# Attention values on four 32-column tiles of TensorE, in one lump for each half of the heads

**Profile.** How to read it: one execution, slowest core, us unless ns; L and a number is a source line. 1 busy time by engine, 2 the same in 40 slices (tenths; PEclk the granted TensorE clock), 3 DMA queues, 4 the chain that set the end, 5 groups by cost and what they waited for, 6 DMA issues and landing times.

```text
span 169.9 us, 2316 instructions
## 1 busy us (share of the span) xinstructions
PE 144.7 (85%) x714; PEld 105.8 (62%) x714; DVE 129.5 (76%) x364; ACT 77.9 (46%) x131; POOL 41.3 (24%) x63
## 2 busy tenths in 40 slices
PE   0079976499998999879896899999899989999993
PEld 0055744386765667446562556578688869888892
DVE  4895999399697769946999569439998996995651
ACT  3124789713579473883618574761212122222120
POOL 7619871526502000500313041200002200200000
PEclk9999995559999999999999999999999999999999
DMA  4890214100042003300000000000000010010011
GB/s 116 239 214 2 32 46 108 31 0 4 22 101 64 0 4 93 93 0 2 2 0 4 0 0 0 0 0 0 4 2 0 0 64 4 0 62 0 0 66 62
DMA packets 7723, 6.11 MB, mean 36 GB/s; under 512 B 3787, under 2 KB 5631, under 8 KB 7711
## 3 DMA queue, kind: packets, MB, share of 16 engines
q1 hardware_dynamic: 6991, 5.69, 12.8%
q0 software_dynamic: 288, 0.14, 0.5%
q10 hardware_dynamic: 432, 0.13, 0.3%
HBM read 2.55 MB, written 1.05 MB: 21 GB/s over the span
## 4 chain that ended last, share of the span: by engine, by line
PE 62%; DVE 18%; ACT 12%; issue 4%; DMA 2%; POOL 1%; DVEq 0%; ACTq 0%
PE acc L1031 16%; PE dring L1070 6%; PE sring L1070 6%; PE sring L1014 5%; PE dring L1113 4%; PE dring L996 3%; DVE MX L674 3%; PE dring L984 3%; PE acc L1113 3%; ACT KX L507 3%; ACT KX L496 2%; DVE RD L713 2%; DVE AR L862 2%; PE acc L1088 2%; PE post L1042 2%
## 5 line engine op out<-in xcount | busy, mean ns | idle before, releaser
L1031 PE MATMUL acc<-PROB,VBD 128*128 128x512 f32 (+1 forms) x80 | 41.4, 599 | 0.0
L1014 PE MATMUL sring<-QX,KX 128*128 128x512 f32 (+1 forms) x48 | 33.5, 725 | 2.2 <-ACT QX L558 2.2
L515 ACT ACTIVATE PROB<-sring 128x512 f32<-128x512 f32 (+1 forms) x40 | 23.5, 595 | 20.7 <-PE sring L1014 20.5
L674 DVE TENSOR_REDUCE MX<-dring 128x6 f32<-128x462 f32 (+1 forms) x48 | 25.8, 578 | 7.2 <-PE dring L996 6.9
L568 ACT ACTIVATE XNT<-sring 128x512 f32<-128x512 f32 x20 | 12.0, 600 | 37.8 <-PE sring L1070 37.8
L996 PEld LDWEIGHTS dring<-KX,QX 96*128 96x128 f32 x80 | 15.0, 219 | 9.7 <-issue 4.2
L996 PE MATMUL dring<-KX,QX 96*128 96x308 f32 (+1 forms) x80 | 18.3, 341 | 2.0 <-DVE MX L674 0.9
L1014 PEld LDWEIGHTS sring<-QX,KX 128*128 128x128 f32 (+1 forms) x48 | 9.3, 197 | 13.1 <-issue 8.2
L445 POOL TENSOR_TENSOR EX<-EULER,DM 128x4 f32<-128x4 f32 x4 | 4.0, 1008 | 50.3 <-DVE DM L767 50.3
L862 DVE TENSOR_TENSOR AR<-XNT,acc 128x512 f32<-128x512 f32 x16 | 11.0, 686 | 5.0 <-PE acc L1088 4.8
L1031 PEld LDWEIGHTS acc<-PROB,VBD 128*128 128x128 f32 (+1 forms) x80 | 12.9, 191 | 2.4 <-issue 1.2
(11 more groups left out here) (165 smaller groups left out, 292.2 us busy)
## 6 DMA issues: line engine op xcount, KB each, us to landing
QX<-QH SPq DMA_DIRECT2D x24, 64.0 KB, 2.0
X<-in_x SPq DMA_DIRECT2D x4, 256.0 KB, 4.5
QX<-QL SPq DMA_DIRECT2D x12, 64.0 KB, 2.0
out<-XN SPq DMA_DIRECT2D x3, 256.0 KB, 2.0
WGU<-in_L_ffn_Wg SPq DMA_DIRECT2D x1, 256.0 KB, 5.6
WGU<-in_L_ffn_Wu SPq DMA_DIRECT2D x1, 256.0 KB, 5.6
WD<-in_L_ffn_Wd SPq DMA_DIRECT2D x1, 256.0 KB, 3.0
out<-XN SPq DMA_DIRECT2D x2, 128.0 KB, 1.8
```

The source lines that it names most:

```text
L515: act.activation(PROB[0:rows, n % PR], sring[n % 2][0:rows, :], ACT.Exp, scale=DH ** -0.5).then_inc(exp_ready, 1)
L674: v.tensor_reduce(MX[:, b, n // 3, h0:h1], bank[:, 0:(h1 - h0) * LK].rearrange("p (h k) -> p h k", k=LK), AX.X, ALU.max).then_inc(drained, 1)
L1014: last = pe.matmul(sring[n % 2][0:rows, :], KX[:, b % QB, at:at + rows], QX[:, b % QB, g], start=(k == 0), stop=(k == len(parts) - 1))
L1031: last = pe.matmul(acc[(2 * b + half) % 2][:], VBD[0:rows, b % QB, c, half], PROB[0:rows, n % PR], start=(c == 0), stop=(c == NC - 1))
```

**Timings so far.**

| What | Before |
|---|---|
| time, median of 3 runs (lowest to highest) | 171.77 us (171.75 to 173.47) |
| the profiled execution: its own time, and the span of its trace | 171.78 us, 169.9 us |
| TensorE busy (PE) | 144.7 us, 85% of the span |
| VectorE busy (DVE) | 129.5 us, 76% |
| ScalarE busy (ACT) | 77.9 us, 46% |
| share of the span in the chain that ended last, by engine | PE 62%, DVE 18%, ACT 12%, issue 4% |
| the costliest line of that chain | PE acc L1031, 16% (the products by the values) |

**Task.**

```python
def xattn(q_input, kv_input, key_padding_mask, ...):      # x is (4, 512, 128), ctx is (4, 77, 128)
    q = q_input @ W_Q + b_Q; k = kv_input @ W_K + b_K; v = kv_input @ W_V + b_V   # then 16 heads of 8
    sim = jnp.einsum('bhqd,bhkd->bhqk', q, k) / jnp.sqrt(jnp.float32(D_H))
    sim = jnp.where(mask, neg_inf, sim)
    attn = jax.nn.softmax(sim, axis=-1)
    out = jnp.einsum('bhqk,bhkd->bhqd', attn, v)
    return out.transpose(0, 2, 1, 3).reshape(B, LQ, D_MODEL) @ W_O + b_O

x = x + jnp.tanh(g_xattn[0]) * xattn(layernorm(x), ctx_1024, mask, ...)
x = x + jnp.tanh(g_ffn[0]) * ffn(layernorm(x), ...)       # top-2 routed experts plus a shared one, all SiLU gated
```

**Patch.** The product of a chunk with its values is no longer one matmul with 128 output columns. TensorE's columns are taken as four tiles of 32, each with a start of its own (`tile_position`), and tile k makes 32 of the 128 output rows of `acc` from the three chunks alone that are not zero there. So a half takes 12 matmuls with 32 columns in three parts of four, in place of five with 128. All twelve are issued in one lump, in the step where the fifth product stood before. The chunks of a half are taken in the order 0, 3, 1, 4, 2, and the one or two chunks of each part feed all four tiles. PROB has seven buffers in place of four. The completion count of the products becomes four counts, one for each tile. Most entries of the table of steps move by zero to three steps, and the row maxima of a batch are spread over its steps in another way.

```diff
 QB = 3
-PR = 4
+PR = 7
 HR = 4
 LAG = 2
 CHUNKS = CH * B
 FFN = FC * B
-MAX_RUN = [2, 2, 2, 2, 2, 1, 1]
+MAX_RUN = [2, 1, 2, 3, 2, 2, 0]
 MAXJ = [(0, 6), (6, 12), (12, 16)]
+ORDER = [0, 3, 1, 4, 2]
+UNITS = [[(0, 0), (3, 1)], [(1, 0), (4, 1)], [(2, 0), (2, 1)]]
 
...
+    "vr": [2, 4, 7, 18],
+    "mx": [None, 1, 10, 20],
+    "inverse0": [9, 15, 25, 38],
+    "normalise0": [12, 19, 27, 39],
+    "project": [14, 24, 34, 45],
+    "ln2": [16, 26, 36, 48],
+    "weights": [26, 34, 46, 52],
...
 
     b, k = n // FC, n % FC
     return b, (k - 1) % FC if b < B - 1 else k
+
+
+def hid_slot(n):
+
+    return (n % HR + NC) % PR
...
         t1_done = sem("t1_done"); q_done = sem("q_done"); bo_done = sem("bo_done")
-        s_done = sem("s_done"); pv_done = sem("pv_done");
+        s_done = sem("s_done"); pv_done = [sem(f"pv_done{k}") for k in range(4)]
...
             def exp(n):
-                rows = chunk_rows(n % NC)
+                rows = chunk_rows(ORDER[n % NC])
                 act.wait_ge(s_done, n + 1)
-                if n >= PR:
-                    act.wait_ge(pv_done, n - PR + 1)
+                if n >= PR and (n - PR) % NC == 0:
+                    for k in range(4):
+                        act.wait_ge(pv_done[k], 3 * ((n - PR) // NC + 1))
                 act.activation(PROB[0:rows, n % PR], sring[n % 2][0:rows, :], ACT.Exp, scale=DH ** -0.5).then_inc(exp_ready, 1)
...
-                act.wait_ge(pv_done, NC * (n + 1))
+                for k in (2, 3) if half == 0 else (0, 1):
+                    act.wait_ge(pv_done[k], 3 * (n + 1))
                 act.activation(LD[num], acc[n % 2][den, :], ACT.Ln).then_inc(ln_ready, 1)
...
                 v.wait_ge(rd_ready, n + 1)
+                for k in (0, 1) if half == 0 else (2, 3):
+                    v.wait_ge(pv_done[k], 3 * (n + 1))
                 if b >= 1:
                     v.wait_ge(o_done, b)
                 v.tensor_tensor(AT[num], acc[n % 2][num, :], RD[num], ALU.mult).then_inc(at_ready, 1)
...
-                    v.wait_ge(pv_done, CHUNKS - HR + n + 1)
+                    if n % 2 == 0:
+                        for k in range(4):
+                            v.wait_ge(pv_done[k], 3 * (2 * B - 1 + n // 2))
...
             def scores(n):
                 b, i = n // CH, n % CH
-                half, c = i // NC, i % NC
+                half, c = i // NC, ORDER[i % NC]
                 rows = chunk_rows(c)
...
-            def weigh(n):
-
-                b, i = n // CH, n % CH
-                half, c = i // NC, i % NC
-                rows = chunk_rows(c)
-                if c == 0 and 2 * b + half >= 2:
-                    pe.wait_ge(at_ready, 2 * b + half - 1)
-                if i == 0:
+            def weigh(m, part):
+
+                b, half = m // 2, m % 2
+                if part == 0 and m >= 2:
+                    pe.wait_ge(at_ready, m - 1)
+                if part == 0 and half == 0:
                     pe.wait_ge(den_ready, b + 1)
-                    pe.wait_ge(drained, DRAIN[("vr", b, 0)] + 1)
-                if i == NC - 1:
                     pe.wait_ge(drained, DRAIN[("vr", b, 1)] + 1)
-                pe.wait_ge(exp_ready, n + 1)
-                last = pe.matmul(acc[(2 * b + half) % 2][:], VBD[0:rows, b % QB, c, half], PROB[0:rows, n % PR],
-                                 start=(c == 0), stop=(c == NC - 1))
-                last.then_inc(pv_done, 1)
+                pe.wait_ge(exp_ready, NC * m + min(2 * part + 2, NC))
+                for shift in (0, 2):
+                    for c, q in UNITS[part]:
+                        k, n, rows = q + shift, NC * m + ORDER.index(c), chunk_rows(c)
+                        cols = slice(GR * k, GR * k + GR)
+                        pe.matmul(acc[m % 2][cols, :], VBD[0:rows, b % QB, c, half, cols], PROB[0:rows, n % PR],
+                                  start=(part == 0), stop=(part == 2), tile_position=(0, GR * k)).then_inc(pv_done[k], 1)
...
                 if LAG <= now < CHUNKS + LAG:
-                    weigh(now - LAG)
+                    if (now - LAG) % NC == NC - 1:
+                        for part in range(3):
+                            weigh((now - LAG) // NC, part)
                 elif now >= CHUNKS + LAG:
                     down(now - CHUNKS - LAG)
```

More of the change, by code:

```diff
@@ L93 @@
 STEP = {
[6 rows of a table removed]
-    "last_normalise": [41, 42],
[L103 to L107, removed]
+    "ln1_stats": [None, None, 0, 5],
+    "ln1_apply": [None, None, 1, 8],
+    "t1": [None, None, 3, 11],
+    "xnt": [None, None, 2, 11],
+    "q": [None, None, 4, 13],
+    "qh": [None, None, 2, 13],
+    "ql": [None, None, 5, 13],
+    "k": [None, None, 4, 13],
+    "kx": [None, None, 3, 13],
+    "vr": [2, 4, 7, 18],
+    "den": [None, None, None, 18],
+    "mx": [None, 1, 10, 20],
+    "split_max": [None, 7, 16, 26],
+    "mt": [None, 7, 18, 28],
+    "inverse0": [9, 15, 25, 38],
+    "normalise0": [12, 19, 27, 39],
+    "inverse1": [12, 20, 31, None],
+    "normalise1": [14, 24, 34, None],
+    "last_normalise": [41, 42],
+    "project": [14, 24, 34, 45],
+    "residual": [15, 24, 36, 45],
+    "ln2": [16, 26, 36, 48],
+    "t2": [17, 28, 38, 49],
+    "x2h": [17, 27, 38, 49],
+    "x2l": [16, 27, 39, 49],
+    "logits": [19, 29, 41, 50],
+    "sum": [20, 31, 39, 49],
+    "first_pick": [20, 32, 43, 50],
+    "pick": [22, 33, 45, 50],
+    "weights": [26, 34, 46, 52],
+    "rt": [28, 37, 48, 54],
+    "wo": [0],
+    "bo": [2],
+    "bias": [2],
 }
@@ L408, in denominators @@
                 if b >= QB:
-                    pool.wait_ge(pv_done, CH * (b - QB + 1))
+                    for k in range(4):
+                        pool.wait_ge(pv_done[k], 6 * (b - QB + 1))
                 pool.tensor_tensor(VBD[:, b % QB].rearrange("p c a (t n) -> p c (a t) n", t=2)[:, :, 1:3], BD[:].rearrange("p c h d -> p c (h d)").unsqueeze(2).to_broadcast([P, NC, 2, D // 2]),
@@ L664, in keys_vr @@
                 if i == 0 and b >= QB:
-                    v.wait_ge(pv_done, CH * (b - QB + 1))
+                    for k in range(4):
+                        v.wait_ge(pv_done[k], 6 * (b - QB + 1))
                 v.tensor_tensor(VBD[:, b % QB, first:last].rearrange("p c a (t n) -> p c (a t) n", t=2)[:, :, 0:4:3],
@@ L710, in last_normalise @@
                 num, den, toks = slice(64, P), slice(0, 64), slice(S // 2 * part, S // 2 * (part + 1))
-                v.wait_ge(pv_done, NC * (n + 1))
+                for k in range(4):
+                    v.wait_ge(pv_done[k], 3 * (n + 1))
                 v.wait_ge(at_ready, n - 1)
@@ L856, in hidden @@
                     for at in (slice(0, S // 2), slice(S // 2, S)):
-                        v.tensor_tensor(HID[:, n % HR, at], SL[:, n % 2, at], bank[:, at], ALU.mult).then_inc(last_hidden, 1)
+                        v.tensor_tensor(HID[:, hid_slot(n), at], SL[:, n % 2, at], bank[:, at], ALU.mult).then_inc(last_hidden, 1)
                 elif c == FC - 1:
-                    v.tensor_tensor(HID[:, n % HR], SL[:, n % 2], bank[:], ALU.mult).then_inc(drained, 1)
+                    v.tensor_tensor(HID[:, hid_slot(n)], SL[:, n % 2], bank[:], ALU.mult).then_inc(drained, 1)
                 else:
@@ L863, in hidden @@
                     v.wait_ge(ar_ready, EC * b + c + 1)
-                    v.tensor_tensor(HID[:, n % HR], AR[:, n % 2], bank[:], ALU.mult).then_inc(drained, 1)
+                    v.tensor_tensor(HID[:, hid_slot(n)], AR[:, n % 2], bank[:], ALU.mult).then_inc(drained, 1)
             for now in range(CHUNKS + FFN):
@@ L1111, in down @@
                         bank = post
-                    last = pe.matmul(bank[:, D * t:D * t + D], HID[:, n % HR, P * t:P * t + P], WDG[:, c],
+                    last = pe.matmul(bank[:, D * t:D * t + D], HID[:, hid_slot(n), P * t:P * t + P], WDG[:, c],
                                      start=(k == 0 and t in first), stop=(k == FC - 1 and t in final), skip_group_check=True)
```

**Estimate beforehand.** TensorE was taken to bound the attention steps, busy 74.4 of 80 us. Tiles save 13.8 us, form changes add 1 to 2, and half the saving, about 6.5 us, counts: 165.2 us, range 158.5 to 175.0.

**Effect.** Run time went up by 2.8%.

The changed kernel takes 178.24 us (median of 4 runs, 176.35 to 180.54) against 171.82 us for the kernel before: slower by a ratio of 1.0281, with a 95% interval of 1.0222 to 1.034. The profiled execution took 178.16 us, with a span of 176.4 us.

A forecast was written before the change was run, and what follows sets the result against it.

The forecast's parts named there:

- four tiles run side by side: Attention steps, products by the values: a part of four tiles costs one old product, a half 2.6 us instead of 4.3.
- change of form: Each half's products: going into the tiled form and back adds 0.1 to 0.2 us, 1 to 2 us in all.
- strongest way to a slower kernel: Each half's products: only neighbouring tiles overlap, 5.6 us instead of 4.3, kernel about 179 us; slower by over 1% had chance 0.24.
- TensorE's work falls: Attention steps: eight halves save 13.8 us of TensorE, less 1 to 2 us for added changes of form.
- I count half of the saving, about 6.5 us: Whole kernel: only half of the TensorE time saved in the attention steps shortens the run, giving 165.2 us.
- handovers between engines: Attention steps: with TensorE at about 62 us and VectorE at 60 of 80, close to even, each handover between them costs.

**Why the prediction was wrong.**

The prediction gave 165.2 us, faster; the kernel took 178.24 us, slower by a ratio of 1.0281.

- **That four tiles run side by side was right.** It put a half's products at 2.6 us plus a small change of form; a lump takes 2.7 to 2.8 us at full clock, against 4.3 us for five whole products. Its strongest way to a slower kernel, tiles that overlap only with their neighbours at 5.6 us a half and a kernel of 179 us, came near the time by chance: no lump at full clock took that long. The change of form was right too, though no row had shown it: it was put at 0.1 to 0.2 us, and a part of four tiles standing alone took 0.13 us more than one whole product (0.99 against 0.86 us).
- **That TensorE's work falls was right, with the size nearly so.** It expected 13.8 us less 1 to 2, and eight lumps of 2.7 in place of 4.3 us are 12.8 us. TensorE's busy time in the attention steps, counted as at full clock, went from 75.1 to 65.3 us, 9.8 us less; why this is less than the lumps saved stays open.
- **The step that failed is the one from work saved to time saved: "I count half of the saving, about 6.5 us".** It left about 6 us to handovers between engines. Waiting and the clock took 15.2 us: idle time of TensorE rose from 5.7 to 13.9 us, and the time lost at half clock, by estimate, from 2.8 to 9.9 us. The two together ate the 9.8 us saved and 5.4 us more. The clock stood in the prediction as a constant, read off a kernel in which TensorE was nearly always busy; that a TensorE with less to do would lose it was left out.

**The main cause of the measured outcome** is that TensorE, with 9.8 us less to do, waited 8.2 us longer for the other engines, and that behind these waits its granted clock fell from 2.4 to 1.2 GHz for 17 us of the attention steps, which by estimate cost 7.0 us more than before. The products by the values had stood one behind each score, while ScalarE took exponentials, and by their place filled time in which TensorE would have waited; that last is argued from the order of the work and not tested by itself. Runs that undo a part of the change bear on both halves of this, the clock more plainly than the waits:

- *The lump makes waits, but is not all of them.* While TensorE works through it, it makes no scores. In ScalarE's fixed order the division of that half stands ahead of the next exponentials, so ScalarE waits for the whole lump, 15.8 us in all (2.8 before), and TensorE then waits for exponentials, 4.2 us (none before) of its 8.2 us of new idle time. With whole products in the lump, and TensorE's work undiminished, the kernel took 186.35 us and TensorE idled 15.1 us. With the table of steps of before, putting the products into lumps took the tiled kernel from 177.47 to 184.14 us; ScalarE's wait for the products was 8.7 us there and TensorE idled 15.1 us, so the place of the division is not all of it. With the new table, the kernel took 178.24 us with the lump and 178.19 us with the lump undone, where TensorE still idled 12.4 us in place of 13.9: undoing the lump alone would not have saved this change. There TensorE waited longest for the rows that VectorE normalises, 4.9 us (2.3 us before the change); what brings that wait about stays open.
- *The shorter products lose the clock.* Without the lump and with the table of steps of before, whole products in groups of two chunks took 174.26 us, tiled ones 177.47 us, although TensorE does less. With 15 useless products in three of its gaps the tiled kernel took 174.08 us, 3.4 us less for more work; its mean clock rose from 0.92 to 0.94. In the changed kernel itself 20 such products cut the time at 1.2 GHz from 17 to 7 us and the median by 1.9 us, which alone is not clear of noise; 70 of them, mostly outside gaps, made it 183.19 us.

The Trainium skill, "TensorEngine Tiling (Array Packing)", Performance Considerations, PSUM Bottleneck, says that "Tiling speeds up TensorE but not PSUM evacuation". The traces agree: the exponentials out of PSUM took 595 ns before and 593 ns after.

What stays open: whole products taken in groups of two, two and one chunks cost 2 us against the kernel before, and how much of that is the grouping, the order of chunks or the seven buffers was not tried; nor was what in the new table makes up for the lump.

**What to carry to other kernels.**

Work of an engine that lies where it would wait otherwise is nearly free; before cutting it, look in the chain and the waits for what the engine would do in its place, and count only what is left once the others' busy time (here VectorE's 60 of 80 us before the change) and their queues in fixed order set the pace. A saving on TensorE in a kernel of mixed work can cost its clock: read the granted clock by stretch in the new profile before looking for anything else. A lump moves the first use of its result behind all of it, and whatever stands in another engine's queue behind that use waits too.

**What the runs showed of the hardware.**

- Four 32-column tiles with float32 products, two instructions each, reach 3.7 times the rate of one after the other: 24 in 2.79 us, where 24 x 0.43 would be 10.3 us. A part of four such tiles between other products takes 0.99 us, against 0.86 us for one whole product.
- The granted clock fell behind stretches in which TensorE had been idle for 2.05 us of 4.3, 3.3 us of 10.2 and 3.8 us of 13.7, and then stayed low for 3.4, 3.4 and 10.2 us although TensorE was busy for 16.4 of these 17.1 us. In the kernel before, 3.0 us of idle time in 20 us brought no fall. Useless products can hold the clock up: 15 of them, with tiles, no lump and the table of before, raised its mean from 0.92 to 0.94 and made the kernel 3.4 us faster.
